# One PSUM bank moved from the ring of scores to the ring of shifted scores in a two-layer cross-attention kernel

## The diff under test

The ring `sc` has two banks instead of three, and the ring `st` three instead of two. The number of PSUM banks, of instructions and their order on each engine stay; the waits name another use of the ring (`k - SR + 1`, `k - TR + 1`).

```diff
-SR, TR = 3, 2
+SR, TR = 2, 3
```

## What the kernel has to compute

```
q, k, v = split heads of x@Wq+bq, ctx@Wk+bk, ctx@Wv+bv
scores  = q k^T * scale + mask
out     = softmax(scores) v            # maximum, exponential, sum
x       = layernorm(out@Wo + bo + x) * gamma + beta          # layer 0
h       = softmax(q1 k1^T * scale) v1 @ Wc + x               # layer 1, q1 from layernorm(x)
y       = h + gelu(layernorm(h)@fc + fcb) @ proj + pb
```

## Where the time went without the edit

| | |
|---|---|
| time, median of 3 runs | 524.95 us (520.93 to 525.17) |
| span of the profiled execution | 522.7 us |
| TensorE (PE) busy | 461.0 us, 88% |
| VectorE (DVE) busy | 328.4 us, 63%; 242.7 us of it the 384 maxima |
| ScalarE (ACT) busy | 317.4 us, 61%; 225.5 us of it the 384 exponentials (143.8 + 81.7) |
| chain that ended last | PE 58%, DVE 21%, ACT 8% |

### One profiled run, no edit

How to read it: one execution, slowest core, us unless ns; L and a number is a source line. 1 busy time by engine, 2 the same in 40 slices (tenths; PEclk the granted TensorE clock), 3 DMA queues, 4 the chain that set the end, 5 groups by cost and what they waited for, 6 DMA issues and landing times.

```text
span 522.7 us, 7645 instructions
## 1 busy us (share of the span) xinstructions
PE 461.0 (88%) x2737; PEld 215.2 (41%) x2737; DVE 328.4 (63%) x606; ACT 317.4 (61%) x614; POOL 130.3 (25%) x188
## 2 busy tenths in 40 slices
PE   4667789999999989999999999999999899889666
PEld 2313333333342242333232323455566577466456
DVE  3898797778776637767869788777636835211110
ACT  1402266765677657577757777687676694777231
POOL 6254113323245530444004400430100200010010
PEclk9958799999999999999999999999999999999869
DMA  7594301542107663104500202135202100000000
GB/s 240 154 243 155 93 8 43 150 115 63 43 24 245 198 208 101 44 12 136 176 28 20 57 7 62 37 96 155 86 13 85 34 0 3 22 1 1 20 0 21
DMA packets 37027, 41.80 MB, mean 80 GB/s; under 512 B 5176, under 2 KB 31420, under 8 KB 36188
## 3 DMA queue, kind: packets, MB, share of 16 engines
q1 hardware_dynamic: 35732, 40.55, 26.1%
q10 hardware_dynamic: 1256, 0.74, 0.5%
HBM read 25.38 MB, written 15.60 MB: 78 GB/s over the span
## 4 chain that ended last, share of the span: by engine, by line
PE 58%; DVE 21%; ACT 8%; DMA 4%; issue 3%; SPq 2%; POOL 2%; ACTq 0%; POOLq 0%; DVEq 0%
PE misc L865 18%; PE sc L879 12%; PE st L900 12%; DVE mx L665 9%; PE outp L928 8%; PE outp L931 4%; DMA kd<-parts 3%; ACT pt L777 3%; DVE z L698 2%; PE misc L940 2%; SPq L415 2%; DVE st L688 2%; PE misc L989 2%; DVE wmlp L640 1%; DVE mkp L642 1%
## 5 line engine op out<-in xcount | busy, mean ns | idle before, releaser
L665 DVE TENSOR_REDUCE mx<-sc 128x1 f32<-128x512 f32 x384 | 242.7, 682 | 93.3 <-PE sc L879 93.2
L777 ACT ACTIVATE pt<-st 128x512 f32<-128x512 f32 x256 | 143.8, 596 | 53.5 <-PE st L900 53.1
L879 PE MATMUL sc<-ks,qs 96*128 96x512 bf16 (+1 forms) x320 | 126.0, 397 | 18.1 <-DVE mx L665 10.7
L900 PE MATMUL st<-qs,ks 99*128 99x512 bf16 (+1 forms) x384 | 123.7, 349 | 2.2 <-ACT pt L777 0.5
L777 ACT ACTIVATE pt<-st,kmcol 128x512 f32<-128x512 f32 x128 | 81.7, 685 | 35.0 <-PE st L900 33.9
L879 PEld LDWEIGHTS sc<-ks,qs 96*128 96x128 bf16 (+1 forms) x320 | 31.2, 98 | 114.7 <-DVE mx L665 69.1
L928 PE MATMUL outp<-pt,vs 128*9 128x512 f32 x512 | 66.9, 595 | 0.0
L578 POOL TENSOR_TENSOR mres<-mres,mparts 16x128 f32<-16x128 f32 x24 | 10.9, 456 | 200.6 <-ACT mres L820 200.5
L900 PEld LDWEIGHTS st<-qs,ks 99*128 99x128 bf16 x384 | 36.3, 98 | 56.0 <-ACT pt L777 40.6
L371 POOL TENSOR_TENSOR pf<-pf,parts 128x512 f32<-128x512 f32 (+1 forms) x18 | 20.8, 1154 | 81.6 <-ACT pf L811 60.6
L736 DVE TENSOR_TENSOR z<-misc,res 128x128 f32<-128x128 f32 x16 | 4.7, 292 | 51.7 <-PE misc L865 51.7
(11 more groups left out here) (87 smaller groups left out, 439.9 us busy)
## 6 DMA issues: line engine op xcount, KB each, us to landing
qd<-parts SPq DMA_DIRECT2D x48, 128.0 KB
kd<-parts SPq DMA_DIRECT2D x48, 128.0 KB
ks<-kd SPq DMA_DIRECT2D x4, 800.0 KB
mkp<-kd SPq DMA_DIRECT2D x4, 800.0 KB
qs<-qd SPq DMA_DIRECT2D x16, 192.0 KB, 4.1
cxT<-in_ctxT SPq DMA_DIRECT2D x4, 512.0 KB, 4.7
wmlp<-in_mask SPq DMA_DIRECT2D x1, 2048.0 KB, 8.4
qs<-qd SPq DMA_DIRECT2D x4, 400.0 KB
```

The source lines that it names most:

```text
L665: dve.tensor_reduce(mx[:, n % 2, c:c + 1], sc[k % SR][:], AX.X, ALU.max, negate=True).then_inc(s_sr, 1)
L777: act.activation(pt[:, s % 3, j, :], stb[k % TR][:], ACT.Exp, bias=bias).then_inc(s_ex, 1)
L879: ins = pe.matmul(sc[k % SR][:], queries_of(n)[0:R, h, t * P:(t + 1) * P], keys_of(n)[0:R, h * NG[layer] // NH[layer], :], start=True, sto ...
L900: ins = pe.matmul(bank[:, i * LQ:(i + hs) * LQ], keys_of(n)[0:R, h * NG[layer] // NH[layer], kt * P:(kt + 1) * P], queries_of(n)[0:R, h:h ...
```

## A guess before measuring

The prediction took in-order TensorE to be close to the limit in the attention steps. About +12 us for undisturbed steps, some +5 for disturbed ones and about -4 for the third shifted bank gave +13: 538 us, range 528 to 551.

## On the chip

The kernel now needs 6.4% more time.

| | before | after |
|---|---|---|
| time, median | 524.47 us (520.93 to 525.17) | 558.75 us (554.89 to 561.74) |
| ratio to before, 95% interval | | 1.0644 (1.0583 to 1.0705): slower |
| span of the profiled execution | 522.7 us | 554.4 us |
| TensorE / VectorE / ScalarE busy | 461.0 / 328.4 / 317.4 us | 476.9 / 330.5 / 321.0 us |

The changed kernel is 34.3 us slower (558.75 less 524.47); the prediction had +13 us and a range up to 551.

A forecast was written before the change was run, and what follows sets the result against it.

The forecast's parts named there:

- the mechanism: Attention steps: in-order TensorE, with two score banks, holds the third and fourth score products for maxima, and everything behind them.
- the size of the undisturbed step: One attention step without other work: from 3.08 us to about 3.29 us, 0.21 more.
- In perhaps 60: Of 96 steps, those where no dense product gives VectorE time to catch up: about +12 us.
- the price of a disturbance: Steps where VectorE has normalising work between its maxima: one score bank less of slack adds some 5 us.
- The 10.7 us of waits for a maximum: TensorE's waits in the profile before, 10.7 us in all, placed where VectorE has normalising work between its maxima.
- the credit of 4 us for the third shifted bank: 2.4 us of waits for the exponential, and a little in the last eight steps without scores: about -4 us.

## Afterwards

### Why the prediction was wrong

A step here is one round of four score products, each of which needs VectorE to have emptied a score bank, and of four shifted products; there are 96. Right was the mechanism and the size of the undisturbed step. TensorE works strictly in order, so a ring that holds one product holds all behind it; with two score banks the third and fourth score product of a step wait for a maximum, and the step goes from 3.08 to 3.29 us, as forecast from the trace of before.

Wrong was how often that step occurs. "In perhaps 60" of 96 steps, about 12 us, was assumed; the trace has 24 steps that grew by this 0.2 us, 4.95 us together. Steps with dense products grew by 0.1 us or nothing in most cases, and the plain steps of layer 1 were already at TensorE's own pace, 3.30 us before and 3.32 after.

Wrong, and the step that failed, was the price of a disturbance: "one bank less of slack should add some 5 us" where VectorE has other work between its maxima. The steps in which VectorE splits the mask or does residuals and layer norms lost 23.8 us of the 31.5 by which the 96 steps together grew, and this is the main cause of the measured outcome. For the splits, 13.4 of the 23.8 us, experiments show it. With the six late splits of the mask taken out of both kernels, the gap between three and two score banks falls from 34.3 to 19.9 us. With each split moved one maximum later the kernel with two score banks took 551.04 instead of 558.75 us, and with three there was no difference (ratio 1.0021). For the layer norms and residuals the step lengths of the two traces alone show it.

The 5 us had no working of its own, and the rows it pointed at were misread. The 10.7 us of waits for a maximum were put down to VectorE's normalising work; in the trace of before 9.1 us of them stand in steps 4 to 22, most of it at the splits of the mask, which the prediction does not name, 1.6 in step 0, and none in the steps with layer norms. Waits are also only what remains of a disturbance after the slack; they don't say how much the slack was hiding. A split of 2.7 us in front of a dense product showed no wait in one place before (step 20, 5.99 us) and cost 2.92 us after (8.91). The layer norms of layer 0 showed no wait for a maximum before and cost 5.5 us after.

Not in the sum at all was the granted clock. TensorE's busy time grew from 461.0 to 476.9 us for the same products, half of the loss, and in steps 5 to 13, with four of the splits, 7.7 of the 9.5 us lost are such longer work, at a mean granted clock of 0.74 instead of 0.92. In the changed kernel a wait of 2.7 us in step 11 was followed by 10.2 us at a granted clock of 0.50, the lower of the two levels (1.2 and 2.4 GHz), and step 12 took 5.35 us where 3.29 is its length at the full clock. The changed kernel with one shifted bank left unused (two and two) took 557.12 us; with TensorE kept busy in three of its waits, by products that nobody reads, it took 551.16, of which 4.2 to 6.0 us can be put down to the clock. These products started 0.427 us apart in the first of the waits, at a granted clock of 0.50, and 0.216 us apart in the other two, at 1.00. The Trainium skill, "TensorE: Matmul & The Clock Gate", section "Wait — 56ns, not 53.3ns?", states starts 426.7 ns apart for products of 512 columns at the low clock and 215.7 ns at the high one. The trace agrees.

Wrong was also the credit of 4 us for the third shifted bank. Two and two banks took 557.12 us, two and three 558.75, with overlapping intervals of their ratios: beside two score banks it gives nothing back that was measured. The waits for the exponential fell from 2.4 to 0.3 us with it and stood at 1.9 without it, and neither shows in the time; the end, from the start of the last step on, did not get shorter (81.6 us before, 82.1 after). The Trainium skill, "Perfetto Trace Analysis", section "Matmul Optimizations", advises to leverage all 8 PSUM banks; here a bank left unused cost nothing that was measured.

How the rest divides between wait and clock the traces show in part. Of the 5.5 us of the layer norms in layer 0, about 1.4 are the clock: step 58 with the one behind it took 9.37 us at granted clocks of 0.80 and 0.85, and its like, step 42 with the one behind it, 7.96 us at 1.00. The 2.7 us of the first five steps do not come from a clock that fell: it stood at 0.50 to 0.60 in the first four in both kernels and at 1.00 in the fifth. Of the 4.9 us of layer 1, 1.2 were lost at the full clock (steps 82 and 90); how the other 3.7 divide stays open, as the clock fell in these steps in every kernel with two score banks. No run isolated any of the three.

### What to carry to other kernels

In this kernel the ring between an in-order producer and a consumer that is interrupted had to be sized by the interruptions and not by its waits in the steady step: ask which instruction stands first behind the product that would be held one place earlier, and count everything that loses its cover. Waits that a profile shows are those that the present depth fails to hide, and they say nothing of what one bank less uncovers. Ask then whether a longer wait lets the clock fall, as it did here behind some waits of TensorE and not behind others. If the bank can't be had, placing the interruption differently can give some of it back, here 7.7 of 34.3 us; what one step gains the next may lose again, so the sum over all of them counts.

### What the runs showed of the hardware

Useless work made the kernel faster. Eleven extra products of TensorE, 2.4 us of work at the full clock, in a wait of 2.7 us took 4.0 us off that step and the two behind it, because the granted clock stayed at 1.00 instead of falling to 0.50 for the work that followed. The same eleven in an equally long wait, behind which the clock had not fallen, gained nothing. In the kernel before with its shorter waits for VectorE the mean granted clock was 0.964, in the changed kernel 0.938.
